# First phase in token-tile pairs with x split on GpSimd, last stores issued in the attention phase, 512-column second product of the experts

## What was changed

Three places change. In the first phase the weights are centred over the input channels instead of x (so the product no longer needs the mean of x), the mean and variance of each token come from VectorE's BATCH_NORM instructions on a second copy of x with tokens on the partitions (`x_row`), the LOW part of x is made on GpSimd, which also issues the loads of x from block 2 on, and all engines are written out in 16 steps of one pair of token tiles, without the hardware loop. The part of the last block's stores that attention does not need for head 0 is issued at the start of attention's SyncE program. In the experts, the second product takes w2's HIGH and LOW parts as one 512-column operand for h's HIGH part, and VectorE adds the two halves.

```diff
+            def store_head(b):                      # SyncE; only the rows of head 0
+                for kind, rows in enumerate((q_rows, k_rows)):
+                    sp.wait_ge(low_done, 2 * (PAIRS * b + PAIRS - 1) + kind + 1)
+                    for r, part in enumerate(ROW_PARTS[kind]):
+                        sp.dma_start(rows[r * D:(r + 1) * D, 0, tokens].bitcast(F32),
+                                     parts[0:D, u, kind, 0, part].bitcast(F32)).then_inc(row_stored[u], DMA)
+            for b in range(NB):
+                store_head(b)
+                if b + 1 < NB:
+                    store_others(sp, b)
             for u in range(2):
-                store(NB // 2 - 1, u)
-            for buffer_stored in stored:
-                sp.wait_ge(buffer_stored, START + DMA * STORES * NB // 2)
+                sp.wait_ge(row_stored[u], DMA * ROW_STORES * NB // 2)
...
         @block.gpsimd
+            def low_x(b):
+                pool.wait_ge(x_high, b + 1)
+                nc.gpsimd.tensor_tensor(x_parts[:, b % 2, LOW], x_blk[:, b % 2],
+                                        x_parts[:, b % 2, HIGH].bitcast(F32), ALU.subtract).then_inc(x_low, 1)
+            def load(b):
+                pool.wait_ge(x_low, b - 1)
+                nc.gpsimd.dma_start(x_blk[:, b % 2], x_blocks[:, :, b * TB:(b + 1) * TB]
+                                    ).then_inc(x_loaded[b % 2], DMA)
+                pool.wait_ge(stats_done, b - 1)
+                nc.gpsimd.dma_start(x_row[:, b % 2], row_blocks[:, b]).then_inc(row_loaded[b % 2], DMA)
+            low_x(0)
+            pool.wait_ge(x_low, 1)
             nc.gpsimd.memset(q_rows[3 * D:, :].bitcast(F32), 0.0).then_inc(rows_set, 1)
             pool.wait_ge(rows_set, 1)
             nc.gpsimd.memset(k_rows[3 * D:, :].bitcast(F32), 1.0).then_inc(rows_set, 1)
+            pool.wait_ge(rows_set, 2)
+            load(2)
+            for b in range(1, NB):
+                low_x(b)
+                if b + 2 < NB:
+                    load(b + 2)
...
         @block.tensor                               # means(), variances() of x removed
+            for n in range(NP):                     # NP = 16 pairs
+                pe.wait_ge(x_low, n // PAIRS + 1)
+                if n >= 2:
+                    pe.wait_ge(hat_done, n - 1)
+                product(ps_qk, n, QK_COLS).then_inc(qk_ready, 1)
+                if n >= 2:
+                    pe.wait_ge(v_copied, n - 1)
+                product(ps_v, n, V_COLS).then_inc(v_ready, 1)
+                if n > 0:
+                    turn(n - 1)
+            turn(NP - 1)
...
         @block.scalar
+            for n in range(NP):
+                b, p = n // PAIRS, n % PAIRS
+                square(n)
+                if p == 0 and b + 1 < NB:
+                    split_x(b + 1)
+                copy_v(n)
+                roots(n)
+                if n > 0:
+                    split(n - 1)
+                if p == 0 and b + 1 < NB:
+                    deviation(b + 1)
+            split(NP - 1)
...
         @block.vector                               # center() and x_low() of x removed
+            def statistics(b):
+                for s in range(TS):
+                    last = nc.vector.bn_stats(stats[:, s], x_row[:, b % 2, s])
+                for s in range(TS):
+                    last = nc.vector.bn_aggr(moments[:, s], stats[:, s])
+            for n in range(NP):
+                b, p = n // PAIRS, n % PAIRS
+                sums(n)
+                if b + 1 < NB:
+                    if p == 0:
+                        statistics(b + 1)
+                    else:
+                        deviations(b + 1)
+                normed(n)
+                if n > 0:
+                    low(n - 1)
+            low(NP - 1)
+    return lambda sp: store_others(sp, NB - 1)
...
 def attention(...)
     def sync(sp):
+        last_stores(sp)
+        wait_for_parts(sp)
         load(1)
...
 def expert_phase(...)
-        ps_y = ps("ps_y", [P, CH, C], F32)
+        ps_y = ps("ps_y", [P, CH, 2, C], F32)
...
-                pe.wait_ge(bias_added, START + t)
+                pe.wait_ge(y_summed, START + t)
                 for j in range(HJ):
...
                     for s in range(CH):
-                        for n, (a, b) in enumerate(TERMS):
-
-                            mm = nc.tensor.matmul(ps_y[:, s], h[:, a, j, s * P:(s + 1) * P], w2[u][:, b, j],
-                                                  start=j == 0 and n == 0 and s == 0,
-                                                  stop=j == HJ - 1 and n == len(TERMS) - 1, skip_group_check=True)
+                        rows = slice(s * P, (s + 1) * P)
+
+                        nc.tensor.matmul(ps_y[:, s, HIGH], h[:, LOW, j, rows], w2[u][:, HIGH, j],
+                                         start=j == 0, stop=False, skip_group_check=True)
+                        mm = nc.tensor.matmul(ps_y[:, s], h[:, HIGH, j, rows], w2[u][:, :, j],
+                                              start=False, stop=j == HJ - 1, skip_group_check=True)
...
-                nc.vector.tensor_tensor(y_bias[:], ps_y[:], b2_all[:, bass.ds(e, 1)].to_broadcast([P, CH, C]), ALU.add
-                                        ).then_inc(bias_added, 1)
+                nc.vector.tensor_tensor(y_bias[:], ps_y[:, :, HIGH], b2_all[:, bass.ds(e, 1)].to_broadcast([P, CH, C]),
+                                        ALU.add).then_inc(bias_added, 1)
+                dve.wait_ge(bias_added, t + 1)
+                nc.vector.tensor_tensor(y_sum[:], y_bias[:], ps_y[:, :, LOW], ALU.add).then_inc(y_summed, 1)
```

More of the change, by code:

```diff
@@ L71, in qkv_phase @@
     HIGH, LOW = 0, 1
-    CHUNK_TERMS = [(c, parts) for c in range(CC) for parts in ((HIGH, HIGH), (HIGH, LOW), (LOW, HIGH))]
+    TERMS = [(HIGH, HIGH), (LOW, HIGH), (HIGH, LOW)]
     ROW_PARTS = [(HIGH, LOW, HIGH), (HIGH, HIGH, LOW)]
-    STORES = 2 * CC + 2 * len(ROW_PARTS[0])
+    ROW_STORES = 2 * len(ROW_PARTS[0])
+    x_blocks = x.rearrange("(c p) t -> p c t", p=P)
+    row_blocks = x_pos.rearrange("(b s p) c -> p b s c", p=P, s=TS)
+    w_view = w_qkv_t.rearrange("(c p) o -> p c o", p=P)
     with ExitStack() as ctx:
         sb, ps, sem = allocators(nc, ctx)
-        w_qkv = sb("w_qkv", [P, CC, 3 * C], F32)
+        parts = sb("parts", [P, 2, 2, CC, 2, TB], F32R)
+        w_raw = sb("w_raw", [P, CC, 3 * C], F32)
+        w_cen = sb("w_cen", [P, CC, 3 * C], F32)
         w_parts = sb("w_parts", [P, 2, CC, 3 * C], F32R)
@@ L96, in qkv_phase @@
+        std = sb("std", [P, TS, 1], F32)
+        rstd = sb("rstd", [P, 2, TS], F32)
+        rstd_temp = sb("rstd_temp", [P, 2, TS, NH], F32)
+        sq = sb("sq", [P, STEP, QK], F32)
         sum_sq = sb("sum_sq", [P, STEP * NH], F32)
[L97 to L100, removed]
+        root = sb("root", [P, STEP, NH], F32)
+        norm = sb("norm", [P, STEP, NH], F32)
@@ L110, in qkv_phase @@
-        x_odd_loaded = sem("x_odd_loaded")
+        hat = sb("hat", [P, 2, STEP, QK], F32)
+        ident = sb("ident0", [P, P], F32)
+        psum = ps("psum0", [P, 8, TB], F32)
+        ps_qk = psum[:, 0:4].rearrange("p (u s) o -> p u s o", u=2)
+        ps_v = psum[:, 4:6].rearrange("p u (s o) -> p u s o", s=STEP)
+        ps_turn = psum[:, 6:8].rearrange("p k (c t) -> p k c t", c=CC)
+        ps_mean = psum[:, 6:8]
+        w_qk_loaded = sem("w_qk_loaded")
+        w_v_loaded = sem("w_v_loaded")
@@ L111, in qkv_phase @@
+        x_loaded = [sem(f"xc{u}_loaded") for u in range(2)]
+        row_loaded = [sem(f"xr{u}_loaded") for u in range(2)]
+        x_first = [sem(f"xc{u}_first") for u in range(2)]
+        row_first = [sem(f"xr{u}_first") for u in range(2)]
         temp_loaded = sem("temp_loaded")
-        consts_set = sem("consts_set")
+        consts_set = sem("consts0_set")
         ident_set = sem("ident0_set")
@@ L130, in qkv_phase @@
[L130 to L140, removed]
+        w_mean = sem("w_mean")
+        w_centered = sem("w_centered")
@@ L141, in qkv_phase @@
+        w_high = sem("w_high")
+        w_low = sem("w_low")
+        x_high = sem("x_high")
+        x_low = sem("x_low")
+        stats_done = sem("stats_done")
+        moments_done = sem("moments_done")
+        std_done = sem("std_done")
+        rstd_done = sem("rstd_done")
+        rstd_temp_done = sem("rstd_temp_done")
+        qk_ready = sem("qk_ready")
         v_ready = sem("v_ready")
+        squared = sem("squared")
+        summed = sem("summed")
         v_copied = sem("v_copied")
-        even_stored = sem("even_stored")
@@ L144, in qkv_phase @@
-        odd_stored = sem("odd_stored")
-        ident = sb("ident0", [P, P], F32)
-        block = ctx.enter_context(nc.Block())
[L148 to L158, removed]
+        root_done = sem("root_done")
@@ new lines, in qkv_phase, with store_others @@
+        norm_done = sem("norm_done")
+        guard_done = sem("guard_done")
+        rnorm_done = sem("rnorm_done")
+        factor_done = sem("factor_done")
```

(173 more changed lines are left out.)

291 lines of the change are left out of this document (77 added, 214 removed).

## The computation

```python
x = x + conv_attention(ln_c(x))        # x: 256 channels x 4096 tokens, 8 heads of 32
# ln_c: (x - mean over channels) / std over channels, per token
# qkv = w_qkv @ ln_c(x); q, k are L2-normalised per head; softmax(q k^T * temperature) v; w_proj
t = tokens(x)                          # 4096 x 256
xf = layernorm(t)
gate_logits = xf @ Wg + bg             # 8 experts, top 2, softmax of the two
for e in range(8):
    h = gelu(xf @ W1[e] + b1[e])       # 256 -> 1024
    out += w_dense[:, e] * (h @ W2[e] + b2[e])   # 1024 -> 256
x = from_tokens(t + out)
```

## Where the time went without the edit

| what | value |
| --- | --- |
| median of 3 executions | 1812.67 us |
| profiled execution: its own time | 1813.2 us |
| profiled execution: span | 1811.4 us |
| granted TensorE clock, mean | 0.977 of full speed |
| busy over the span: PE, DVE, ACT, POOL | 96%, 81%, 74%, 13% |
| busy in 40 to 60 us (20 us): PE, DVE, ACT, POOL | 19.73, 17.00, 12.31, 0.00 us |
| busy in 100 to 120 us (20 us): PE, DVE, ACT, POOL | 20.00, 17.16, 11.73, 0.00 us |
| VectorE in a block: centring x (L378), LOW part of x (L384) | 1216, 1224 ns each |
| BATCH_NORM_STATS2, 128x256 f32 (L1069), and its aggregate (L1075) | 409, 147 ns each |
| GpSimd's two memsets of 32x8192 f32 (L212, L214) | 6.92 us each |
| first q/k matmul (L258) starts | 12.53 us |
| PE's part of the chain that ended last: ps_y L1428, ps_h L1416 | 12%, 11% of the span |

### Profiler output for the unedited kernel

How to read it: one execution, slowest core, us unless ns; L and a number is a source line. 1 busy time by engine, 2 the same in 40 slices (tenths; PEclk the granted TensorE clock), 3 DMA queues, 4 the chain that set the end, 5 groups by cost and what they waited for, 6 DMA issues and landing times. The chain is left out here.

```text
span 1811.4 us, 30489 instructions
## 1 busy us (share of the span) xinstructions
PE 1745.8 (96%) x11438; PEld 1079.2 (60%) x11439; DVE 1466.9 (81%) x1315; ACT 1340.4 (74%) x1808; POOL 238.1 (13%) x242
## 2 busy tenths in 40 slices
PE   8978999999999999999999999999869999999997
PEld 6863444444444444444444444444859999999997
DVE  6877999999999999999999999999865555555543
ACT  4547889888888888888888898886246655555543
POOL 3000000000000000000000000000004544445544
PEclk9999999999999999999999999999959999999999
DMA  3663002002002002002002002003514433344223
GB/s 110 209 211 90 6 1 65 6 1 65 6 1 62 10 1 60 12 1 57 14 1 56 15 1 83 1 1 100 180 29 112 94 65 76 80 93 93 44 44 41
DMA packets 59742, 99.56 MB, mean 55 GB/s; under 512 B 11061, under 2 KB 41525, under 8 KB 58165
## 3 DMA queue, kind: packets, MB, share of 16 engines
q1 hardware_dynamic: 45244, 78.21, 14.8%
q0 software_dynamic: 14400, 20.01, 7.0%
HBM read 59.75 MB, written 35.29 MB: 52 GB/s over the span
## 5 line engine op out<-in xcount | busy, mean ns | idle before, releaser
L663 ACT ACTIVATE probs<-psum 128x1024 f32<-128x1024 f32 x1024 | 967.7, 1036 | 129.6 <-PE psum L571 121.3
L698 DVE TENSOR_TENSOR group_sum<-group_sum,probs 128x2048 f32<-128x2048 f32 x416 | 953.4, 2292 | 41.9 <-ACT probs L663 1.9
L571 PE MATMUL psum<-q_rows,k_rows 128*128 128x512 f32 x2048 | 594.6, 418 | 11.1 <-POOL ident L923 10.9
L571 PEld LDWEIGHTS psum<-q_rows,k_rows 128*128 128x128 f32 x2048 | 350.9, 189 | 372.0 <-ACT probs L663 302.9
L583 PE MATMUL psum<-probs,v_tokens 128*32 128x512 f32 x4096 | 513.1, 601 | 0.0
L1468 ACT ACTIVATE h_raw<-ps_h,b_cur 128x256 f32<-128x256 f32 x296 | 122.3, 464 | 173.3 <-PE ps_h L1416 173.3
L583 PEld LDWEIGHTS psum<-probs,v_tokens 128*32 128x32 f32 x4096 | 99.0, 109 | 222.8 <-issue 169.2
L1519 DVE TENSOR_TENSOR h_parts<-h_raw,h_parts 128x512 fp32r<-128x512 f32 x148 | 102.5, 692 | 130.4 <-ACT h_parts L1473 130.3
L1370 POOL DMA_INDIRECT out<-y,s_cols x74 | 120.8, 1633 | 63.2 <-DVE y L1534 39.6
L926 POOL MEMSET dump_zero<- 128x512 f32 x1 | 0.5, 530 | 970.2 <-PE psum L571 970.2
L1416 PE MATMUL ps_h<-xt_parts,w_first 128*128 128x256 f32 x960 | 120.3, 285 | 2.0 <-DVE xt_parts L1506 1.6
(11 more groups left out here) (174 smaller groups left out, 1037.6 us busy)
## 6 DMA issues: line engine op xcount, KB each, us to landing
qk_parts<-parts SPq DMA_DIRECT2D x32, 512.0 KB, 3.7
w_raw<-W SPq DMA_DIRECT2D x16, 1024.0 KB, 5.8
k_rows<-qk_parts SPq DMA_DIRECT2D x21, 512.0 KB
q_rows<-qk_parts SPq DMA_DIRECT2D x7, 1024.0 KB
x_blk<-x SPq DMA_DIRECT2D x8, 512.0 KB, 3.7
x_blk<-x_rows SPq DMA_DIRECT2D x8, 512.0 KB, 5.5
out<-x_res SPq DMA_DIRECT2D x8, 512.0 KB, 3.3
tok<-x_tok SPq DMA_DIRECT2D x8, 512.0 KB, 3.7
```

What stands on the lines that cost most here:

```text
L571: mm = nc.tensor.matmul(ps_s[:, unit % NS, j * TB:(j + 1) * TB], k_rows[:, h % 2, kt * P:(kt + 1) * P], q_rows[:, h % 2, q0:q0 + TB], star ...
L663: nc.scalar.activation(probs[:, m % NP, half * HQ:(half + 1) * HQ], ps_s[:, unit % NS], ACT.Exp).then_inc(exp_done, 1)
L698: nc.vector.tensor_tensor(group_sum[:, (NG * n + g) % 2], first, probs[:, m % NP], ALU.add).then_inc(add_done, 1)
```

## Forecast, written ahead of the run

The prediction took TensorE to bound the time where the change acts. First phase minus 9 us, experts minus 9 us and attention unchanged gave minus 18 together: 1794 us, range 1780 to 1804.

## On the chip

Run time went down by 1.1%.

The kernel after takes 1792.01 us (median of 4 executions, 1791.52 to 1793.33) against 1813.1 us before; the ratio is 0.9887, with a 95% interval of 0.9873 to 0.9901. The profiled execution took 1791.72 us, its span is 1789.9 us, and the granted TensorE clock was 0.976 of full speed on average.

What follows compares the result with a forecast made beforehand.

Steps and rivals of the forecast that it cites:

- the first phase: First phase as a whole: shorter blocks, block 1's late start and fewer stores at the end sum to minus 9 us.
- the experts: Experts' second product: each pair of matmuls merged into one saves 0.016 us, 16 pairs in 37 tiles; sum minus 9 us.
- What bounds the first phase: First phase: means and variances, 1.88 and 1.84 us a block, leave TensorE, which needs about 10 us; VectorE becomes the limit.
- The size of the block: First phase: a block falls from 13.6 to 12.2 us, 1.4 us saved, about 10 us over seven blocks.
- The late start of block 1: First phase: GpSimd makes block 1's LOW part only after two memsets of 6.92 us, so it starts late: plus 4 us.
- The end of the phase: Last LOW part to attention's first weight load, 9.6 us before: without four large stores, 3 us less.
- Attention: Attention stage: stays as it was.
- The added sum on VectorE: Experts: VectorE's extra addition, 0.69 us, hides behind the next tile's first product, except in the last tile.
- The way to a slower kernel: First phase: GpSimd's subtraction and loads make a block 16 us, about 20 us lost, whole near 1823 us; chance of slower 0.05.

## Afterwards

### Why the prediction was right, and where its terms were not

The predicted 1794 us (1812.67 - 18 is 1794.67) stands beside 1792.0 us, but two terms of its sum missed in opposite directions: the first phase brought 19.3 us in the trace instead of 9 us, and the experts 3 to 4 us instead of 9 us. The direction and the limits of the engines were forecast; that the sum came within 3 us was luck.

**What bounds the first phase.** The prediction said that TensorE is the limit before, that the removed means and variances (3.7 us a block) free it, and that VectorE becomes the limit. This was right. With only this work put back on TensorE, and everything else as in the new kernel, a steady block took 13.67 us, against 13.89 us on average before and 11.33 us in the new kernel. The whole took 1804.6 us, 12.6 us more than the new kernel by the medians (in the profiled execution, the longest of its four, attention began 17.2 us later). **This is the main cause of the 21 us: the centred weights and VectorE's statistics took the means and variances from TensorE, and a block fell from 13.89 to 11.33 us.** That VectorE limits the new block was shown by making its statistics twice: 1.31 us more work made the block 1.15 us longer. It follows that the relief of VectorE is a part of the cause, which no run took away by itself. As an estimate from these rows, VectorE's 10.9 us a block would be about 12.1 us with the LOW part of x (1.22 us) still on it and 13.3 us with the centring of x (1.22 us) as well, and then little of the 2.56 us would be left.

**The size of the block.** The prediction took 1.4 us off a block, 13.6 to 12.2 us. Both ends were off. 13.6 us was one block; the seven took 12.77 to 15.15 us, 13.89 on average. And 12.2 us came from VectorE's busy time of 11.4 us plus gaps that the old order had; in the new order VectorE is 96% busy with about 10.9 us of work (54.21 us in a stretch of five blocks), since the four statistics instructions overlap and take 1.39 us together where 4 x 0.41 had been counted, and their four aggregates 0.38 us where 4 x 0.15 had been. Seven times 2.56 us are 17.9 us, and the step to the last block, which has no statistics left to make, saves 1.4 us more. That makes 19.3 us where 10 had been counted, ahead of the late start below; it is by chance the same number as the gain of the whole phase.

**The late start of block 1.** Forecast at plus 4 us because GpSimd's two memsets stand between the LOW parts of blocks 0 and 1. The trace has VectorE's first normalised q and k 2.2 us later than before and the first block 2.4 us longer than the steady ones, 4.6 us together. With one memset moved ahead of block 0's LOW part, block 1's product started 2.5 us earlier, the first block took 10.64 instead of 13.71 us and attention began 3.85 us earlier. So the memsets were rightly named and the size was near, but not all of it is the late LOW part: 2.0 of the first 2.2 us are a small VectorE instruction that took 2.14 instead of 0.18 us beside a memset, in block 0, and the first block also met a lower granted clock. Neither was in the forecast; both are told in the last section.

**The end of the phase.** Forecast at minus 3 us for the four large stores that now leave in the next phase; from the last LOW part to attention it was minus 1.9 us, and the last block itself was 2.7 us shorter, which the sum had left out. With the four stores put back into the first phase the kernel took 1798.8 us, 6.8 us more. So they matter more than forecast in this kernel, in which they would be issued after all the small ones; against the kernel before they show less, and why was not tested.

**The experts.** The step that failed: "each saves 0.237 - 0.221 = 0.016 us". Done alone, the change in the experts brought 3.9 us (1808.9 against 1812.9 us) instead of 9 us; in its profiled execution the part behind attention became 3.1 us shorter. A tile's second product fell by 0.12 us on average (207.5 to 203.1 us over 36 tiles), not by 0.26. Starts in the new kernel show the price: from the 256-column matmul at 1540.10 us to the 512-column one at 1540.22 us 0.12 us, and from there to the next 256-column one at 1540.45 us 0.23 us. Over all tiles the medians are 0.118 and 0.230 us. The figure of 0.221 us came from runs of 512-column matmuls only; alternating with 256-column ones, the next matmul starts 0.230 us after a 512-column one, and 16 times the 0.009 us between them is 0.14 us, what the tile's saving lacks. It is not the layout: with w2's two parts side by side the product still took 5.64 us. What in the alternation costs the 0.009 us was not tried further. The Trainium skill, "TensorE: Matmul & The Clock Gate", section "Back-to-back issue gap", gives 131 ns as the sustained spacing of 512-column matmuls in a stream of weight load and matmul pairs, and about 216 ns for an isolated one. Here the weights change with every matmul and the stream measures 221 to 230 ns, so the second figure is the nearer one, and the first would have led far astray.

**Attention.** Forecast unchanged; from its first weight load to the first projection matmul passed 1112.2 us instead of 1111.4.

**The added sum on VectorE.** Forecast as hidden except in the last tile. From the start of the last `ps_y` matmul to the end of the span pass 13.4 us before and 14.3 us after, 0.9 us more where 0.7 had been counted; this was right.

**The way to a slower kernel.** Forecast was that GpSimd's subtraction and loads might outlast a block (16 us). The subtraction took 2.41 us in a block of 11.3 us and cost the steady blocks 0.1 to 0.2 us of VectorE's time (last section); GpSimd waited for ScalarE there, 37.5 us in five blocks. It was a fair rival only because no row had its price.

### What to carry to other kernels

Work that leaves the full engine (here the mean and the variance of x on TensorE) shortens every block until the next engine is full; so sum that engine's busy time in the new order, and time a group of like instructions as a group, not one by one. Take the length of a block over all blocks, not from one pair of rows. And take the price of a matmul from a row with the same neighbours: the gain of merging two 256-column matmuls into one of 512 was half of what a pure 512-column stream promised.

### What the runs showed of the hardware

A small VectorE instruction can wait for a GpSimd instruction to which it has no tie. In the kernel after (timeline) the guard on 128x32 elements, 0.18 us elsewhere, took 2.14 us and ended with GpSimd's memset (16.31 + 7.20 = 23.51 us); `rstd_temp`, 0.23 us elsewhere, took 1.42 us and ended at 28.09 us, with GpSimd's subtraction (25.66 + 2.35 = 28.01 us):

```profile
16.31 7.20 POOL L224 MEMSET k_rows<- 32x8192 f32 x1
...
21.41 2.14 DVE L415 TENSOR_SCALAR guarded<-norm 128x32 f32<-128x32 f32 x1
23.59 0.35 DVE L417 RECIPROCAL rnorm<-guarded 128x32 f32<-128x32 f32 x1
...
25.66 2.35 POOL L205 TENSOR_TENSOR x_parts<-x_blk,x_parts 128x1024 fp32r<-128x1024 f32 x1
...
26.67 1.42 DVE L394 TENSOR_TENSOR rstd_temp<-rstd,temp_row 128x64 f32<-128x64 f32 x1
```

The sums (L403) and the statistics (L379), with one SBUF operand each, kept their length beside GpSimd. The Trainium skill, "SBUF — State Buffer", section "Who interferes with whom", says this of the port pair that the two engines share: a VectorE instruction in a 2-port mode contends with any GpSimd instruction, one with two SBUF inputs only with a GpSimd instruction that reads SBUF, and whoever comes first blocks the other whole. It names `tensor_scalar` among the operations that can enter such a mode, and the guard is one; that it ran in that mode no view shows. The trace agrees with both: the one-input guard waited for a memset, the two-input `rstd_temp` for a subtraction, and beside the memset (at 17.66 us) the same `rstd_temp` kept its 0.23 us. In a steady block the same wait costs 0.1 to 0.2 us, on `norm`, which took 0.32 us at 93.45 us instead of 0.19.

GpSimd's subtraction of two 128x1024 operands took 2.34 to 2.41 us, where VectorE took 1.22 us for the same in the kernel before, 1.96 times as long at the median; the Trainium skill, "GPSIMD Engine Reference", section "3.1 Elementwise — side-by-side cycle accounting", states 1.96 times for an addition on 2048 elements, and the trace agrees.

The stall had a second price. While TensorE waited for block 0's `hat` (4.8 us idle before the transposes at 25.58 us) its granted clock fell: 1.00 of full speed in 20 to 24 us, then 0.54 and 0.61 in the next two stretches of 4 us, towards the 1.2 GHz level of its two. With the memset moved it stayed at 1.00 through the same 12 us, and from the start of block 1's q/k product to its first `hat` passed 34.00 - 25.55 = 8.45 us instead of 37.91 - 28.06 = 9.85 us.
